# Query stacks copied group by group, and the other inputs loaded at the start, in a four-layer kernel on eight cores

### What does this kernel compute?

```python
x = x + _layernorm(_L0_attn_ref(_layernorm(x), ...))   # the change acts here
x = x + _layernorm(_L0_ffn_ref(_layernorm(x), weight))
x = x + _layernorm(_L1_attn_ref(_layernorm(x), ...))   # a scan over the batch
x = x + _layernorm(_L1_ffn_ref(_layernorm(x), ...))

def _L0_attn_ref(hidden_states, Wq, Wk, Wv, ...):     # x: (4, 1024, 256), H=16, KV=4, NB=8, W=4
    q = tanh(hidden_states @ Wq.T / tau)              # 16 heads of 8
    k = tanh(hidden_states @ Wk.T / tau)              # 4 heads of 8
    v = sigmoid(hidden_states @ Wv.T / tau)
    qw, kw = windows of W=4 consecutive tokens of q and k    # 32 values a head
    scores = einsum('bhqd,bhkd->bhqk', qw, kw) * scale + bias   # strictly causal
    p = softmax(scores)
    out = einsum('bhqk,bhkd->bhqd', p, vs)            # vs: v moved by one token
    return (out * v_emb1 + (1 - out) * v_emb0) @ Wo.T
```

### What was edited?

The query copies are cut by group: forty-eight of 32 KB in place of twelve of 128 KB for a chunk, each group with a semaphore of its own. Group g of chunk n waits for the last unit of group g of chunk n-2. The key copies of chunk n are issued behind its group 0. TensorE waits for a group's queries at that group's first unit. For chunk 0 the copies of the third part are issued by GpSimd. The inputs that are not needed at once (three rows of x, 3 MB, the matrices of the third layer, masks) are loaded from ScalarE's queue ahead of everything else it does, no longer from SyncE's behind the copies of chunk 1, and the matrix of the second layer at the start of SyncE's bounded part. The columns of Wq are ordered by group, so that a group's queries lie on 32 neighbouring partitions.

```diff
             act.dma_start(c.ident[:, :], a["ident"]).then_inc(c.ident_in, 16)
-            for w, name in ((c.wq1, "wq1h"), (c.wk1, "wk1h"), (c.wv1, "wv1")):
+            for w, name in ((c.wq1, "wq1"), (c.wk1, "wk1h"), (c.wv1, "wv1")):
                 act.dma_start(w[:, :, :], a[name].rearrange("(k p) n -> p k n", p=P)).then_inc(c.first_w_in, 16)
             act.dma_start(c.wo1[:, :], a["wo1h"]).then_inc(c.first_w_in, 16)
+            c.load_rest(act, a)
...
-            c.load_rest(sp, a)
...
-        q_in, k_in = ([c.sem(f"b_{n}_in{i}") for i in range(2)] for n in "qk")
+        q_in = [[c.sem(f"b_q_in{i}{g}") for g in range(G)] for i in range(2)]
+        low_in = [c.sem(f"b_low_in{g}") for g in range(G)]
+        k_in = [c.sem(f"b_k_in{i}") for i in range(2)]
...
+        LOW_LOADS = 16 * TAPS
+
+        def queries_in(n):
+            return Q_LOADS * (n // CPB + 1) - (LOW_LOADS if n % CPB == 0 else 0)
+
+        def load_queries(queue, n, g, parts, landed):
+            ch = n % CPB
+            for e in parts:
+                for tap in range(TAPS):
+                    row = 32 * e + NB * tap
+                    queue.dma_start(Q[row:row + NB, ch, g * HG:(g + 1) * HG, :], qp[32 * g:32 * g + 32, ch, (0, 1, 0)[e], tap:tap + CH]).then_inc(landed, 16)
...
-            def load_queries(n):
-                ch = n % CPB
-                for e in range(3):
-                    for tap in range(TAPS):
-                        row = 32 * e + NB * tap
-                        sp.dma_start(Q[row:row + NB, ch, :, :], qp[:, ch, (0, 1, 0)[e], tap:tap + CH]).then_inc(q_in[ch], 16)
-
+            quant["load"](sp)
             sp.wait_ge(const_ok, 2)
             sp.dma_start(d["k1"][:, :, :, 0:TAPS].rearrange("e b r t -> r e b t"), zeros[:, :, :, :]).then_inc(k_stored, 16)
             sp.dma_start(Q[96:98, :, :, :], a["qbias_wide"]).then_inc(const_in, 16)
@@ -1095,15 +1102,13 @@
                     sp.wait_ge(parts_ok, 1)
                 else:
                     store_keys(sp, n)
-                if n >= 2:
-
-                    sp.wait_ge(pv_done, LAST_UNIT[(n - 1) * G - 1] + 1)
-                load_queries(n)
-                if n > 0:
-                    load_keys(sp, n)
-                if n == 1:
-                    c.load_rest(sp, a)
-                    quant["load"](sp)
+                for g in range(G):
+                    if n >= 2:
+
+                        sp.wait_ge(pv_done, LAST_UNIT[(n - 2) * G + g] + 1)
+                    load_queries(sp, n, g, range(3) if n > 0 else range(2), q_in[n % CPB][g])
+                    if n > 0 and g == 0:
+                        load_keys(sp, n)
...
-                if kt == 0 and h0 == 0 and g == 0:
-                    pe.wait_ge(q_in[qc], Q_LOADS * (b + 1))
+                if kt == 0 and h0 == 0:
+                    pe.wait_ge(q_in[qc][g], queries_in(b * CPB + qc))
+                    if (b, qc) == (0, 0):
+                        pe.wait_ge(low_in[g], LOW_LOADS)
                     pe.wait_ge(k_in[qc], K_LOADS * (b + 1))
...
+                    if event == ("in_rstd", 1):
+                        pool.wait_ge(parts_ok, 1)
+                        for g in range(G):
+                            load_queries(pool, 0, g, (2,), low_in[g])
...
-                        dve.wait_ge(q_in[ch], Q_LOADS * b)
+                        for g in range(G):
+                            dve.wait_ge(q_in[ch][g], queries_in(m - CPB))
+                            if m == CPB:
+                                dve.wait_ge(low_in[g], LOW_LOADS)
...
-        wq1h=i["L0_attn_Wq"].reshape(G * HG, NB, D).transpose(1, 0, 2).reshape(AQ, D).T, wk1h=i["L0_attn_Wk"].reshape(G, NB, D).transpose(1, 0, 2).reshape(AK, D).T,
+        wk1h=i["L0_attn_Wk"].reshape(G, NB, D).transpose(1, 0, 2).reshape(AK, D).T,
```

### What did one profiled run look like?

One profiled execution on the slowest core, in us unless ns is written; L12 is line 12 of the kernel. 1 busy time (PEld: TensorE's weight loads), 2 busy tenths in 40 slices (PEclk: granted clock), 3 DMA queues, 4 the chain that ended last, 5 costly groups with the idle time before them and its releaser, 6 DMA issues. The chain is left out here.

```text
span 942.2 us, 11548 instructions; the slowest of 8 cores (935.5 to 942.2 us)
## 1 busy us (share of the span) xinstructions
PE 709.0 (75%) x4234; PEld 255.9 (27%) x4234; DVE 563.2 (60%) x1167; ACT 522.8 (55%) x577; POOL 76.5 (8%) x122
## 2 busy tenths in 40 slices
PE   1339999499994999499814867767563977999897
PEld 1112323123230323112212322212131522443335
DVE  3205576656574574626577489999958455663023
ACT  0129789468982789478602399888701511445310
POOL 1000010101001010101012000000002460000001
PEclk9759999789996999789955998898776965999899
DMA  3457331505042331500022000000000495000000
GB/s 79 46 85 211 45 53 16 69 8 64 21 48 36 38 54 18 65 3 1 1 80 114 2 0 1 0 1 0 1 4 0 148 173 77 2 2 3 1 0 22
DMA packets 40729, 37.51 MB, mean 40 GB/s; under 512 B 12332, under 2 KB 39084, under 8 KB 40264
## 3 DMA queue, kind: packets, MB, share of 16 engines
q1 hardware_dynamic: 38900, 35.83, 21.2%
q10 hardware_dynamic: 1764, 0.85, 0.5%
HBM read 19.52 MB, written 4.57 MB: 26 GB/s over the span
## 5 line engine op out<-in xcount | busy, mean ns | idle before, releaser
L1226 ACT ACTIVATE b_E<-b_psS,itau 128x1024 f32<-128x1024 f32 (+1 forms) x320 | 302.8, 1045 | 98.2 <-PE b_psS L1137 67.8
L1137 PE MATMUL b_psS<-b_Q,b_K 98*128 98x512 f16 (+3 forms) x768 | 173.4, 339 | 78.1 <-issue 43.6
L1159 PE MATMUL b_psO<-b_E,b_vx 128*9 128x512 f32 (+3 forms) x1536 | 163.0, 499 | 0.0
L1137 PEld LDWEIGHTS b_psS<-b_Q,b_K 98*128 98x128 f16 x768 | 57.1, 99 | 234.1 <-issue 118.1
L1272 DVE TENSOR_TENSOR b_E<-b_E,visible 128x256 f32<-128x256 f32 (+1 forms) x160 | 80.4, 525 | 66.1 <-ACT b_E L1226 66.0
L1755 PE MATMUL p_psZ<-Bp,ident_bf 128*128 128x512 bf16 x192 | 59.9, 426 | 39.0 <-DVE p_u L1846 34.9
L2450 ACT ACTIVATE ao_E<-ao_psS 128x1024 f32<-128x1024 f32 (+2 forms) x48 | 42.2, 881 | 73.4 <-PE ao_psS L2386 73.4
L1866 DVE TENSOR_TENSOR_SCAN p_st<-p_st,p_sq 128x1024 f32<-128x1024 f32 x32 | 73.0, 2282 | 1.2 <-ACT p_sq L1807 1.2
L2464 DVE TENSOR_REDUCE ao_mx<-ao_psM 128x1 f32<-128x512 f32 (+1 forms) x80 | 54.4, 691 | 30.2 <-PE ao_psM L2401 17.4
L1283 DVE STREAM_TRANSPOSE b_OT<-b_psO 128x512 f32<-128x512 f32 x32 | 22.7, 709 | 60.0 <-PE b_psO L1159 60.0
L1769 PE MATMUL p_psY<-p_st,p_ones 128*32 128x512 f32 x128 | 38.2, 726 | 14.2 <-DVE p_st L1873 14.2
(11 more groups left out here) (261 smaller groups left out, 894.6 us busy)
## 6 DMA issues: line engine op xcount, KB each, us to landing
b_Q<-b_qp SPq DMA_DIRECT2D x96, 128.0 KB
x<-in_x SPq DMA_DIRECT2D x3, 1024.0 KB, 12.7
b_K<-k SPq DMA_DIRECT2D x21, 128.0 KB
k<-p_k_parts SPq DMA_DIRECT2D x4, 384.0 KB, 2.7
x<-k SPq DMA_DIRECT2D x3, 384.0 KB
v<-p_vx SPq DMA_DIRECT2D x2, 544.0 KB, 3.2
ao_V<-v SPq DMA_DIRECT2D x4, 272.0 KB, 12.5
x<-in_x SPq DMA_DIRECT2D x2, 512.0 KB, 5.8
```

What stands on the lines that cost most here:

```text
L1137: last = pe.matmul(out[:, h, :], K[0:ROWS, b % 2, g, kt * P:(kt + 1) * P], Q[0:ROWS, qc, g * HG + h0 + h, q0:CH], start=True, stop=not diag)
L1159: last = pe.matmul(psO[s % 2][row:row + M, q0:CH], v, e[:, h, :], start=kt == 0, stop=kt == (qc + 1) * TPC - 1)
L1226: act.activation(view(E[t % E_RING], B_JOBS[t]), view(slot(("scores", t)), B_JOBS[t]), ACT.Exp, scale=c.itau[:, 2:3]).then_inc(e_ready, 1)
```

### How long did it take before?

| | before |
|---|---|
| time, median of 3 runs | 951.95 us (946.3 to 954.43) |
| profiled execution: time; span of the slowest core | 943.98 us; 942.2 us |
| TensorE busy (matmul) | 709.0 us, 75% |
| VectorE busy | 563.2 us, 60% |
| ScalarE busy | 522.8 us, 55% |
| GpSimd busy | 76.5 us, 8% |
| query copies `b_Q<-b_qp` | 96, of 128 KB, issued by SyncE |
| score matmuls `b_psS<-b_Q,b_K` | 768, from 63.4 to 460.7 us |

### Faster or slower?

Run time went down by 3.9%.

| | before | after |
|---|---|---|
| time, median | 949.87 us (946.3 to 954.43, 4 runs) | 912.73 us (911.25 to 943.52, 4 runs) |
| ratio, 95% interval | | 0.9612 (0.9577 to 0.9647) |
| span of the profiled execution, slowest core | 942.2 us | 909.5 us |

A forecast was written before the change was run, and what follows sets the result against it. TensorE was taken to set the pace in the bounded attention, held up by three waits for query copies. 952 - 43 (waits) - 2 (clock) - 4 (start) = 903 us, stated as 905, 8 times in 10 between 894 and 922.

The forecast's parts named there:

- What bounds, and which wait goes: In the bounded attention TensorE sets the pace; its three waits ahead of score matmuls, 43.6 us, are for odd chunks' query copies.
- How they go: Query copies of groups 0 to 2 go out while the chunk before last still runs; only group 3 keeps the old condition.
- all three waits should vanish: about -43 us: In the bounded attention, TensorE's three waits ahead of score matmuls, 43.6 us in all, go entirely, about -43 us.
- The clock: In the attention, the clock, 0.85 in the stretch with the gap and 1.00 in the full one, returns -2 us.
- The start: TensorE's 28.1 us wait for first keys shortens through one query group and smaller copies, against later first tanh: -4 us net.
- the early loads: At the start, 3 MB of inputs moved to ScalarE's queue delay its first tanh; counted within the -4 us net.
- The strongest way to the other side: On SyncE's queue, 96 small copies at 1.9 us take 184 us a batch and bind: some 1,200 us; chance of slower 0.04.

### Why was the prediction right, with its terms off?

**Main cause.** The gain is two things. TensorE no longer stands still for query copies three times, and it starts 9.9 us earlier. Medians over the eight cores: 61.0 to 51.1 us up to the first score matmul, 395.9 to 373.4 us from the first to the last (the attention), and 481.6 to 481.4 us for the rest. These add up to 32.6 us. The whole fell by 37.1 us, from 949.87 to 912.73 us, 4.5 us more than the traces explain; 905 were forecast, 894 to 922 as the range. Part of this nearness is luck: the attention was forecast to give 22.5 us more than it did, and the start, 5.9 us above its forecast, and the unexplained 4.5 us made up for some of that.

**What bounds, and which wait goes: right.** It was said that three waits of TensorE without a named releaser, 43.6 us in all, are waits for the query copies of an odd chunk, the second of the two chunks of a batch row. All three are gone. With two conditions put back, that SyncE copies nothing before the whole old chunk is done and that TensorE starts a chunk only when the queries of all four groups are there, waits for the copies returned, 65.8 us, and the kernel took 959.36 to 960.68 us. Before the change the key copies stood behind the queries on the same queue, and data still moved until shortly before the gap's end (90 GB/s in 186 to 188 us, 19 in 188 to 190). Whether the last query or the last key ended the wait is not named by the trace.

**How they go: half of it.** The prediction put it on the early issue of groups 0 to 2. With that early issue undone, and the reading by group and the keys behind group 0 kept, the kernel took 910.60 to 912.81 us, the same as with all of it. With the early issue kept and TensorE waiting for all four groups again it took 913.92 to 916.35 us. With the keys behind group 0, either condition by group is enough for nearly all of the time. No run had the keys behind all groups again, so what their new place is worth stays open. A unit is one group with one tile of 128 keys. From the last unit of chunk n-2, which frees the place, to the first unit of chunk n, if n is odd, 17.3 us pass (158.69 to 176.03 us before the change). With the issue late, group 0 and the keys are issued in 11 us of these (8.9 and 2.0). With TensorE waiting for all groups, query waits of 16.3 to 22.1 us do remain, but they stand in place of the waits for VectorE told of next.

**The size of that term: wrong, -45 us forecast with the clock, -22.5 measured.** The step that failed is "all three waits should vanish: about -43 us", which took a wait's length for its worth. In the gap TensorE was not the only one behind. Between TensorE's last matmul before the gap, which ends at 176.03 us, and the end of the gap at 189.73 us, VectorE still worked off masks and row statistics. The timeline of the kernel before shows it:

```profile
176.40 1.40 DVE L145 BATCH_NORM_STATS2 b_sums<-x 128x6 f32<-128x256 f32 x4
...
180.14 1.38 DVE L1263 TENSOR_SCALAR norm<-x,b_stats,b_rstd 128x256 f32<-128x256 f32 x4 [1.25 <-POOL b_rstd L158]
181.55 1.22 DVE L1380 TENSOR_REDUCE b_amax<-norm 128x1 f32<-128x1024 f32 x1
182.69 1.35 DVE L1272 TENSOR_TENSOR b_E<-b_E,visible 128x256 f32<-128x256 f32 x3
191.35 0.72 DVE L1283 STREAM_TRANSPOSE b_OT<-b_psO 128x512 f32<-128x512 f32 x1 [7.31 <-PE b_psO L1159]
```

It finished at 184.04 us, 8.0 us into the gap of 13.7. With the gap gone this lateness meets TensorE: 9.1 us of waits for masked tiles and 7.4 us for normalised rows, where there were none and 0.9. On the slowest core of each the sum is -43.6 + 9.1 + 6.5 + 2.5 (the new wait at chunk 1) = -25.5 us. The medians of the eight cores agree: TensorE's idle time in the attention fell from 51.0 to 25.8 us. Its busy time rose by 2.8 us, from 344.8 to 347.6, and the two together are the 22.5 us by which the attention shrank.

Cutting the masking to an eighth of its columns shows the same from the other side: the attention shrinks by a further 9.3 us in the changed kernel, while the kernel before stays where it was, at a ratio of 1.0008 (0.9973 to 1.0043). So VectorE's work became part of the path. It does not show that masking alone is the cause: that run reduced the waits for VectorE to 12.4 us only, and moving the row work sixteen units later turned the waits into others of about the same length (12.0 and 3.1 us).

**The clock: -2 us forecast, some 3 us lost.** The granted clock has two levels, 1.00 (2.4 GHz) and 0.50 (1.2 GHz). Before the change it fell to 0.50 during each long gap and stayed there for the first matmuls behind it. The change takes these stretches away, but the shorter waits for VectorE can bring the same. Core 2 before and core 3 after; each stretch is followed by its length, the busy us of PE, PEld, DVE, ACT and POOL, the clock, the DMA share and GB/s:

```profile
179.00:189.00 10.00, 0.00 (x0) 0.00 (x0) 3.87 (x8) 0.00 (x0) 1.04 (x1) 0.50 0.38 74
189.00:195.00 6.00, 5.27 (x23) 0.95 (x24) 3.40 (x10) 2.23 (x2) 0.00 (x0) 0.50 0.00 1
196.00:206.00 10.00, 9.49 (x90) 3.67 (x83) 4.81 (x11) 7.38 (x9) 0.88 (x1) 1.00 0.01 2
```

```profile
183.00:186.00 3.00, 3.00 (x15) 1.36 (x16) 2.08 (x5) 1.00 (x1) 0.00 (x0) 0.52 0.00 0
187.00:197.00 10.00, 10.00 (x91) 3.30 (x88) 5.89 (x20) 6.61 (x10) 0.33 (x1) 1.00 0.06 15
```

The second pair follows waits of 2.48, 1.66 and 3.70 us within 168 to 182.6 us, between which TensorE was busy. What a lower clock costs shows in eight matmuls of one form, on the timeline of core 3 after the change:

```profile
170.66 0.41 PE L1166 MATMUL b_psO<-b_E,b_vx 128*9 128x128 f32 x8 [2.48 <-DVE b_E L1283]
...
171.53 1.05 PE L1166 MATMUL b_psO<-b_E,b_vx 128*9 128x512 f32 x8
...
182.56 1.49 PE L1183 MATMUL b_psS<-ident_f,attn 128*128 128x128 f32 x8 [3.70 <-DVE attn L1274]
...
268.30 0.52 PE L1166 MATMUL b_psO<-b_E,b_vx 128*9 128x128 f32 x8 [2.48 <-DVE b_E L1283]
...
269.72 1.90 PE L1166 MATMUL b_psO<-b_E,b_vx 128*9 128x512 f32 x8
```

In 1 us stretches with a clock below 1.00 TensorE was busy for 23.6 us of the attention before the change and for 32.8 after it (medians of the cores; both include the start of the attention). Each busy time multiplied by what its clock lacks to 1.00 gives 10.9 and 14.0 us, an estimate of +3.1 us beside the +2.8 measured. With the masking cut it is 8.3 us, and busy time falls by 5.4 us to 342.2. So more than half of the 9.3 us of that run is busy time, of about the size that the clock accounts for. The mean clock of the whole execution did rise, from 0.868 to 0.886 (medians of the cores), but idle stretches count in it too.

**The start: -4 us forecast, -9.9 measured.** What saves and what costs were both named, and only their net was priced. The early loads do cost: ScalarE is held in its issues until 26.7 us and does its first own work, a table load, at 30.96, while TensorE has the first projection of the queries ready at 27.18 us. With the loads put back behind chunk 1 the first score matmul came 6.9 us earlier, at 44.2 us. What is left, 61.0 to 44.2 us, is 16.8 us from the rest of the change: smaller copies, of which one group is enough and of which GpSimd issues a third. No run takes these apart. From the issue of the keys to the first score matmul it had been 24 us beside the large copies (39.16 to 63.37); now it is 11 us (39.84 to 50.98).

**What the prediction did not see: the early loads are needed.** They were counted as a cost alone. With all else of the change kept, putting them back to their old place gave 936.45 us in the shortest execution: the next row's x is then issued at 90.92 us behind 36 small copies, VectorE waits 24.24 us for it, TensorE waits 31.0 us for VectorE (7.4 with the early loads), and the attention takes 25.5 us more. So in the changed kernel the early loads, which cost 6.9 us, save more than three times that: the small copies stand in front of x on SyncE's queue, which got to it at 76.21 us before the change.

**The strongest way to the other side did not come.** It was that small copies fill SyncE's queue until copies bind, at 1.9 us for each, the price of a large copy in a full queue. SyncE's copies took 0.67 us each in the median (0.61 for the large ones), 0.72 with the pauses between them. At that price 96 take some 69 us of a row's 96.6 us (from 96.31 to 192.94 us, the key stores of chunks 2 and 4), and no wait for a query copy is left in the steady part, though chunk 1 starts 2.5 us late. The Trainium skill, page "DMA: Bandwidth & Descriptors", section "Rules for kernel authors", says to join many small transfers, as below 64 KB one mostly pays overhead. The trace agrees on the issue, 0.67 us for 32 KB against 0.61 for 128 KB, and on its price where all copies must land first: with both conditions by group undone the kernel took 959.36 to 960.68 us, more than before the change. What outweighs it in the change is that only twelve of the 48 copies and the keys have to land before a chunk can begin.

### What carries over to other kernels?

A wait's length is not its worth: look at what the other engines still have to finish inside the gap, for that will hold the next work once the gap is gone. Here VectorE's last mask, done 8.0 us into a gap of 13.7, told it. Look also at the clock behind each wait: a long wait may be exchanged for several short ones that lower it as well. Where one buffer is refilled in parts, a condition by part on one side, filling or reading, may be enough, as it was here with the keys issued behind the first part. And when copies are cut smaller, count the issues of the queue in order of time: what stands behind them, here the input of the next row, has to move ahead of them.

### What did the runs show of the hardware that was not expected?

- Issuing can hold an engine for long: three loads of 1 MB took ScalarE 11.79 us and the next, 288 KB, another 5.43 us, while the five issues before them took about 0.5 us each. The engine's first computation, at 30.96 us, stood behind all of them in its order. GpSimd's sixteen copies took 0.54 us each in the median.
- Small copies kept the DMA engines far less busy for the same rate. In 159 to 176 us of the kernel before and in 131 to 148 us of the one after, mostly query copies:

```profile
159.00:176.00 17.00, 16.89 (x151) 6.69 (x148) 13.99 (x35) 14.71 (x17) 1.57 (x2) 1.00 0.54 63
```

```profile
131.00:148.00 17.00, 16.30 (x123) 4.07 (x116) 8.95 (x21) 15.41 (x17) 0.00 (x0) 1.00 0.13 41
```

The last two columns are the mean busy share of the sixteen engines and GB/s: 0.54 at 63 and 0.13 at 41, 2.7 times less engine time for a byte (2.4 times, 0.51 at 62 and 0.15 at 43, in 159 to 168 and 136 to 145 us, where SyncE issues query copies alone). Both kinds move rows of 1 KB. What makes the difference, the size of a copy, the source partitions, or the queueing at the higher rate, was not tried. That this is why the keys land sooner beside small copies is not shown.
- Short waits of TensorE can cost beyond their length: behind waits of 2.48, 1.66 and 3.70 us the granted clock was 0.52 for 3 us of full work, and behind one of 2.48 us eight matmuls took 1.90 us in place of 1.05. The wait of 2.48 us that ended at 170.66 us was followed by no such drop at once.
